# Routed experts: results scattered by token number from the experts' slots, and loaded plainly by the output stage

**Profile.** How to read it: one execution, slowest core, us unless ns; L and a number is a source line. 1 busy time by engine, 2 the same in 40 slices (tenths; PEclk the granted TensorE clock), 3 DMA queues, 4 the chain that set the end, 5 groups by cost and what they waited for, 6 DMA issues and landing times. The chain is left out here.

```text
span 5938.0 us, 66184 instructions
## 1 busy us (share of the span) xinstructions
PE 4886.5 (82%) x20680; PEld 2751.6 (46%) x20680; DVE 2404.1 (40%) x4770; ACT 1515.0 (26%) x3688; POOL 3472.2 (58%) x3393
## 2 busy tenths in 40 slices
PE   8999999420599997899778978468888888888888
PEld 5555558410355554455444544234444444444444
DVE  0012225897122222222222222355566556656654
ACT  2233335360133332333223323101111111111111
POOL 0000000006777777777777777477777777777773
PEclk9999999755799998999889989679999989999999
DMA  8887779982344433333223322333333322222310
GB/s 169 185 182 193 197 182 238 281 279 63 107 118 118 119 115 92 89 96 93 83 83 91 93 85 65 125 94 103 105 109 99 117 83 86 85 86 87 106 56 34
DMA packets 840396, 711.25 MB, mean 120 GB/s; under 512 B 596072, under 2 KB 681710, under 8 KB 836090
## 3 DMA queue, kind: packets, MB, share of 16 engines
q1 hardware_dynamic: 666362, 466.30, 28.8%
q0 software_dynamic: 109312, 139.69, 8.8%
q10 hardware_dynamic: 64512, 102.79, 5.0%
HBM read 440.11 MB, written 385.75 MB: 139 GB/s over the span
## 5 line engine op out<-in xcount | busy, mean ns | idle before, releaser
L1106 POOL DMA_INDIRECT y_ring<-ye,slots x1568 | 1581.5, 1009 | 477.6 <-issue 475.7
L435 POOL DMA_INDIRECT xe<-chunk,slots x1568 | 1543.5, 984 | 477.4 <-issue 477.4
L1139 PE MATMUL cp<-padded,taps_o 128*128 128x448 f32 x4032 | 1635.0, 563 | 62.5 <-DVE padded L1327 62.5
L1139 PEld LDWEIGHTS cp<-padded,taps_o 128*128 128x128 f32 x4032 | 785.1, 198 | 816.5 <-issue 782.3
L923 ACT ACTIVATE hid<-hid_ps,b_cols 128x448 f32<-128x448 f32 x1120 | 710.7, 635 | 1489.0 <-PE hid_ps L877 1391.7
L885 PE MATMUL y_ps<-hid,w_sb 128*128 128x448 f32 x2240 | 940.7, 565 | 0.4 <-DVE yt L948 0.4
L877 PE MATMUL hid_ps<-xt,w_sb 128*128 128x448 f32 x2240 | 891.1, 541 | 1.5 <-DVE xt L942 1.5
L515 POOL MEMSET zeros<- 98x512 f32 x1 | 0.5, 525 | 1108.8 <-POOLq L107 1108.8
L1205 ACT ACTIVATE outb<-cp,shift,s 128x448 f32<-128x448 f32 x224 | 162.3, 725 | 1749.4 <-PE cp L1139 1749.4
L885 PEld LDWEIGHTS y_ps<-hid,w_sb 128*128 128x128 f32 x2240 | 426.0, 201 | 339.9 <-issue 339.2
L1282 DVE SCALAR_TENSOR_TENSOR logits<-y_ring,gates,logits 128x128 f32<-128x128 f32 x1568 | 432.6, 346 | 337.4 <-DMA y_ring<-ye,slots 320.5
(11 more groups left out here) (195 smaller groups left out, 3629.8 us busy)
## 6 DMA issues: line engine op xcount, KB each, us to landing
xe<-zeros SPq DMA_DIRECT2D x16, 3920.0 KB
rows_in<-xe SPq DMA_DIRECT2D x280, 224.0 KB, 2.7
ye<-rows_out SPq DMA_DIRECT2D x280, 224.0 KB, 2.3
xin<-in_x_dram SPq DMA_DIRECT2D x256, 196.0 KB
conv<-rows ACTq DMA_DIRECT2D x256, 196.0 KB
pix<-conv SPq DMA_DIRECT2D x224, 224.0 KB, 5.1
xn<-hat SPq DMA_DIRECT2D x112, 448.0 KB, 4.4
chunk<-xn POOLq DMA_DIRECT2D x112, 448.0 KB, 3.9
```

The costliest lines, as they stand in the source:

```text
L435: pool.indirect_dma_start(out=self.xe[:, :], out_offset=bass.IndirectOffsetOnAxis(ap=self.slots[:, c, n * CHK + j:n * CHK + j + 1], axis=0 ...
L1106: pool.indirect_dma_start(out=y[ch][c][:, j * C:(j + 1) * C], out_offset=None, in_=ye[:, :], in_offset=bass.IndirectOffsetOnAxis(ap=slots[ ...
L1139: last = pe.matmul(cp[i % 2][:, 0:HB * W], taps[:, t, :], padded[b][:, img, hb * HB + kh:hb * HB + kh + HB, kw:kw + W], start=(t == 0), st ...
```

**Old kernel.**

| | before |
|---|---|
| median of 3 runs | 5926.7 us |
| the profiled execution's own time | 5939.78 us |
| its span | 5938.0 us |
| TensorE (PE) busy | 4886.5 us, 82% |
| GpSimd (POOL) busy | 3472.2 us, 58% |
| VectorE (DVE) busy | 2404.1 us, 40% |
| ScalarE (ACT) busy | 1515.0 us, 26% |
| DMA moved | 711.25 MB, mean 120 GB/s |

**Task.**

```python
x = conv7x7_depthwise(input) + dw_bias            # 32 x 128 x 56 x 56
xf = layernorm(x over C).reshape(T, C); logits = xf @ Wg + bg
topv, topi = top_k(logits, 2); wts = softmax(topv)
# by falling wts[:, 0]: each expert keeps its first cap tokens
buf[slot] = x of the token; y = gelu(buf @ W1 + b1) @ W2 + b2
moe = sum over the two choices of y[slot] * gate  # 0 where not kept
x1 = input + x + layer_scale * moe
# layer 1
a_h, a_w = attention(row and column means of x1)  # 8 channels inside
out = silu(bn(conv3x3(x1 * a_w * a_h)))
```

**Change tried.** Each row of `xe` gets two words behind its 128 channels: the token's row number, and its first expert. VectorE makes of them the row of the result (T added for a second choice) and stores it as one more word of the row in `ye`. In the output stage GpSimd goes through the slots in 18 rounds of 8 experts, 896 slots each, from a table of starts: it loads a group plainly, copies the row numbers out, and scatters with 7 indirect DMAs to `yt`, which is laid out by choice and token. Rows with a number out of bounds go nowhere. A chunk of the output stage is loaded plainly from `yt` once as many rounds have landed as a second table says. `yt` is filled with zeros during the expert stage, and the output stage keeps two output buffers in place of four.

```diff
+ROW = C + 2
+YROW = C + 1
+NOWHERE = 1.0e9
+GROUP = 7 * 128
+FILL_ROUNDS = 16
...
-    def load(self, pool, n):
+    def number(self, pool, n):
 
         g, ch = divmod(n, NCHK)
         i = n % self.RING
-        pool.dma_start(self.chunk[i][:], self.xn[g * 128:(g + 1) * 128, ch * CHK * C:(ch + 1) * CHK * C]
-                       ).then_inc(self.chunk_in[i], 16)
+        pool.tensor_scalar(self.chunk[i][:, :, C], self.ids[:, ch * CHK:(ch + 1) * CHK], float(g * 128 * KT), None, ALU.add)
+        pool.tensor_scalar(self.chunk[i][:, :, C + 1], self.first_expert[:, n * CHK:(n + 1) * CHK], 0.0, None, ALU.add
+                           ).then_inc(self.numbered, 1)
...
         pool.wait_ge(self.chunk_in[i], (turn + 1) * 16)
+        if n + 1 < self.chunks:
+            self.number(pool, n + 1)
+        pool.wait_ge(self.numbered, n + 2)
         if n + self.RING - 2 < self.chunks:
             self.load(pool, n + self.RING - 2)
         for j in range(CHK):
                 pool.indirect_dma_start(
                     out=self.xe[:, :],
                     out_offset=bass.IndirectOffsetOnAxis(ap=self.slots[:, c, n * CHK + j:n * CHK + j + 1], axis=0),
-                    in_=self.chunk[i][:, j * C:(j + 1) * C], in_offset=None,
+                    in_=self.chunk[i][:, j, :], in_offset=None,
                     bounds_check=limit, oob_is_err=False).then_inc(self.scattered[i], 16)
...
+class Results:
+
+
+    RING = 3
+
+    def __init__(self, nc, ctx, s, ye, yt):
+        sb = lambda name, shape, dt=F32: ctx.enter_context(nc.sbuf_tensor(name, shape, dt))
+        sem = lambda name: ctx.enter_context(nc.semaphore(name))
+        self.ye, self.yt, self.cap, self.groups = ye, yt, s["CAP"], s["ROUNDS"] * E
+        self.last = s["FIRST"] + 2 * s["T"] - 1
+        self.starts = sb("starts", [128, self.groups], U32)
+        self.rows = [sb(f"result{i}", [128, CHK, YROW]) for i in range(self.RING)]
+        self.index = [sb(f"result_index{i}", [128, CHK], U32) for i in range(self.RING)]
+        self.rows_here = [sem(f"rows_here{i}") for i in range(self.RING)]
+        self.index_here = sem("index_here")
+        self.result_out = [sem(f"result_out{i}") for i in range(self.RING)]
+        self.rounds_out = sem("rounds_out")
+        self.cleared = sem("result_cleared")
+
+    def pad(self, pool):
+
+        pool.memset(self.rows[0][:], NOWHERE).then_inc(self.index_here, 1)
+        pool.wait_ge(self.index_here, 1)
+        for e in range(E):
+            at = e * (self.cap + GROUP) + self.cap
+            pool.dma_start(self.ye[at:at + GROUP, :].rearrange("(p k) c -> p k c", k=CHK), self.rows[0][:]
+                           ).then_inc(self.rows_here[0], 16)
+
+    def load(self, pool, q):
+
+        at = pool.value_load(self.starts[0:1, q:q + 1], min_val=0, max_val=E * (self.cap + GROUP) - GROUP)
+        pool.dma_start(self.rows[q % self.RING][:], self.ye[bass.ds(at, GROUP), :].rearrange("(p k) c -> p k c", k=CHK)
+                       ).then_inc(self.rows_here[q % self.RING], 16)
+
+    def turn_index(self, pool, q):
+
+        padded = 16 * E if q % self.RING == 0 else 0
+        pool.wait_ge(self.rows_here[q % self.RING], padded + 16 * (q // self.RING + 1))
+        pool.tensor_copy(self.index[q % self.RING][:], self.rows[q % self.RING][:, :, C]).then_inc(self.index_here, 1)
+
+    def landed(self, pool, q):
+
+        i = q % self.RING
+        pool.wait_ge(self.result_out[i], 16 * CHK * (q // self.RING + 1))
+        if q % E == E - 1:
+            pool.sem_inc(self.rounds_out, 1)
+
+    def put(self, pool, q, limit, q_end):
+
+        if q >= 2:
+            self.landed(pool, q - 2)
+        pool.memset(self.rows[(q + 1) % self.RING][:], 0.0).then_inc(self.cleared, 1)
+        pool.wait_ge(self.cleared, q + 1)
+        if q + 1 < q_end:
+            self.load(pool, q + 1)
+        pool.wait_ge(self.index_here, q + 2)
+        for j in range(CHK):
+            pool.indirect_dma_start(
+                out=self.yt[:, :],
+                out_offset=bass.IndirectOffsetOnAxis(ap=self.index[q % self.RING][:, j:j + 1], axis=0),
+                in_=self.rows[q % self.RING][:, j, 0:C], in_offset=None,
+                bounds_check=limit, oob_is_err=False).then_inc(self.result_out[q % self.RING], 16)
+        if q + 1 < q_end:
+            self.turn_index(pool, q + 1)
...
+                mine = scatter.first_expert[:, j0:j0 + JS]
+                do(dve.tensor_copy(mine, pick[0][:, 1, j0:j0 + JS]))
+                for e in range(2, E):
+                    do(dve.scalar_tensor_tensor(mine, pick[0][:, e, j0:j0 + JS], float(e), mine, ALU.mult, ALU.add))
...
+                    fold(most[:, 0:GR - 1], kept, ALU.max, first, GR - 1)
+                    do(dve.memset(rounds_needed, 1.0))
+                    do(dve.memset(most[:, GR - 1:GR], float(CAP)))
+                    for r in range(1, s["ROUNDS"]):
+                        do(dve.scalar_tensor_tensor(rounds_needed, most[:], float(r * GROUP), rounds_needed,
+                                                    ALU.is_gt, ALU.add))
+                    do(dve.tensor_copy(needed_out_rounds[:], rounds_needed))
+                    for r in range(s["ROUNDS"]):
+                        do(dve.tensor_scalar(fewer[:], spare[:], float(r * GROUP), float(CAP), ALU.add, ALU.min))
+                        do(dve.tensor_tensor(starts[:, r * E:(r + 1) * E], fewer[:], slot_zero[:], ALU.add))
...
+            results.pad(pool)
...
-                    sp.wait_ge(turned, t - RING + 1)
+                    sp.wait_ge(out_ready, t - RING + 1)
...
-                sp.dma_start(ye[bass.ds(e * CAP + q * NT, NT), :].rearrange("(p k) c -> p k c", k=BLOCKS),
+                sp.dma_start(ye[bass.ds(e * (CAP + GROUP) + q * NT, NT), :].rearrange("(p k) c -> p k c", k=BLOCKS),
...
+            def fill(e, q):
+
+                at = q * s["FIRST"] + e * per_turn
+                sp.dma_start(y_tok[bass.ds(at, per_turn), :].rearrange("(p a r) c -> p a (r c)", p=FP, r=4),
+                             zeros[:].unsqueeze(1).to_broadcast([FP, per_turn // (4 * FP), 4 * C])).then_inc(filled, 16)
+
+            sp.wait_ge(ident_set, 3)
+            for e in range(E):
+                turn(e, e, 0, True, False)
+            with sp.Fori(1, 1 + FILL_ROUNDS) as q:
+                for e in range(E):
+                    turn(q * E + e, e, q, False, False)
+                    fill(e, q)
+            with sp.Fori(1 + FILL_ROUNDS, TILES - 1) as q:
+                for e in range(E):
+                    turn(q * E + e, e, q, False, False)
+            for e in range(E):
+                turn((TILES - 1) * E + e, e, TILES - 1, False, True)
+            sp.wait_ge(filled, 16 * E * FILL_ROUNDS)
             for i in range(RING):
                 sp.wait_ge(tile_out[i], 16 * (TILES * E // RING))
 
...
-                dve.tensor_copy(rows_out[e % RING][0:TM, :, :], back_ps[0:TM, :, :]).then_inc(out_ready, 1)
+                dve.tensor_scalar(second[0:TM, :], rows_in[e % RING][0:TM, :, C + 1], float(e), float(s["T"]),
+                                  ALU.not_equal, ALU.mult).then_inc(second_set, 1)
+                dve.wait_ge(second_set, t + 1)
+                dve.tensor_tensor(rows_out[e % RING][0:TM, :, C], rows_in[e % RING][0:TM, :, C], second[0:TM, :], ALU.add)
+                dve.tensor_copy(rows_out[e % RING][0:TM, :, 0:C], back_ps[0:TM, :, :]).then_inc(out_ready, 1)
...
-    OUTS = 4
+    OUTS = 2
...
+            def load_y(g, ch, first):
+                if not first:
+                    sp.wait_ge(z_ready, (g - 1) * NCHK + ch + 1)
+                elif ch == NCHK - 1:
+                    sp.wait_ge(const_turned, 10)
+                sp.wait_ge(results.rounds_out, sp.value_load(needed[0:1, bass.ds(g * NCHK + ch, 1)], min_val=1,
+                                                             max_val=s["ROUNDS"]))
+                sp.dma_start(y_pair[ch], yt_v[bass.ds(g, 1), :, :, ch * CC:(ch + 1) * CC].rearrange("g p c d -> (g p) c d")
+                             ).then_inc(y_in[ch], 16)
 
...
-            limit = pool.to_reg(s["DROP"] - 1)
-
-            def pair(g, first):
-                for ch in range(NCHK):
-                    n = g * NCHK + ch
-                    if not first:
-                        pool.wait_ge(z_ready, n - NCHK + 1)
-                    if n >= 3:
-
-                        pool.wait_ge(tp_done, n - 2)
-                    if not first or ch == NCHK - 1:
-
-                        pool.wait_ge(y_in[(ch + 1) % NCHK], (g + (ch + 1) // NCHK) * (2 * CHK * 16))
-                    if first and ch == NCHK - 1:
-                        pool.wait_ge(const_turned, 10)
-                    if first:
-
-                        pool.memset(y_ring[:, ch * 2 * CC:(ch + 1) * 2 * CC], 0.0).then_inc(cleared, 1)
-                        pool.wait_ge(cleared, ch + 1)
-                    for j in range(CHK):
-                        for c in range(2):
```

(114 more changed lines are left out.)

**Predicted.** GpSimd's indirect DMA issue was taken to bound the output stage, with TensorE pacing after the change. From 5927 us, less 324 in the output stage, plus 95 in expert stage and routing: 5698, forecast as 5700 us, between 5590 and 5870.

**Outcome.** Slower: a run takes 14.9% more time than it did.

The kernel became slower: 6816.3 us, the median of 8 runs (6811.74 to 6819.35), against 5929.65 us before in the runs beside them. The ratio is 1.1493, with a 95% interval from 1.1481 to 1.1506.

What follows compares the result with a forecast made beforehand.

Steps and rivals of the forecast that it cites:

- The step that failed: Output stage: a round of eight groups frees 6.4 of the 112 chunks, and GpSimd waits for nobody downstream.
- GpSimd would need 11.2 us a group, 1610 us in all: Output stage: 1008 scatters take 1324 us; memset, load and index copy about 2 us a group; 1610 us in all.
- TensorE would then pace at about 107 us a pair: Output stage: TensorE takes 16 pairs at 107 us, 1712 us; the stage falls from about 2230 us to 1906.
- the expert stage and the routing would cost 95 us: Numbering and a wait add 0.8 us to each of 104 chunks, 80 us; table and first expert 15 us of routing.
- The zero fill and two output buffers: Strongest slower case: zeros delay scatters and tile loads by 200 us, buffers stall TensorE another 224 us; near 6120 us.
- the prediction's sum: Whole kernel: 5927 - 324 + 95 = 5698 us, the output stage's gain against the cost in expert stage and routing.

**Why the prediction was wrong.**

It forecast 5700 us, between 5590 and 5870, and faster with a chance of 0.83; 6816.3 us were measured, slower by 14.9%.

- **The step that failed** was that a round, 896 slots of each of the eight experts, frees 6.4 of the 112 chunks. That took the slots of all experts to fill evenly, at 140 a chunk. The table releases a chunk by the expert that is furthest along, and in these inputs the fullest expert fills at about 365 a chunk (by the reference's numbers on the host 59% of first weights are exactly 1, and ties go to the earlier token), so that after 43 chunks all but 120 of its 15680 slots are filled. The profile after shows two or three chunks released every 96 us, 41 in 17 rounds, with TensorE busy 210 of 500 us meanwhile; the 18th round released the other 71 at 5628 us, and they took the 1182 us that were left. This is the main cause. With the same groups in the order in which chunks need them, and each chunk released by its own count of groups, the kernel took 5818.59 us, 998 us less than the 6816.3 us. With the ties taken away by a factor in the exponential it took 5837.87 us, and the same factor in the kernel before gave 5935.42 us, no difference to its 5932.13 us.
- **That GpSimd would need 11.2 us a group, 1610 us in all,** was right in kind: 11.86 us were measured for a group, and the stage's indirect DMAs stretch from 3899.2 to 5625.9 us, 1727 us. The seven scatters took 9.0 us of a group, where 9.2 were forecast; memset, load and index copy took 2.9 us where 2 were estimated, 1.27 us of it a gap ahead of the load, whose address is read into a register there. The Trainium skill, Perfetto Trace Analysis, section "DMA Instruction — SWDGE (GPSIMD)", says that the profile's end of such an instruction is when its last descriptor is written, not when the data have moved. The trace agrees: from 4200 to 5200 us GpSimd's indirect DMA for results took 987 ns where the DMA share was 0.36, and 1000 ns with the groups in order of need, where it was 0.63; and in the change as made its data landed 2.3 us after the issue at the median.
- **That TensorE would then pace at about 107 us a pair, and the stage take 1906 us,** held where chunks were released in time. With the groups in order of need the stage took 1928 us (5817.6 less 3889.34), with the ties taken away 1940 us. By the loads of results with the groups in order of need, a pair of seven chunks took 109 us (4913.10 to 5568.01 us for six). TensorE was then busy 483 of 500 us at a clock of 0.98, against 430 at 0.92 before.
- **That the expert stage and the routing would cost 95 us,** 80 in GpSimd's period of a chunk and 15 in routing, came to 112 us: 97 in the period and 13 ahead of GpSimd's first pause. The period grew by 0.94 us instead of 0.8. The two numbering operations took 0.54 us of it; the rest is that the chunk's load takes 0.44 us longer to issue, which the prediction left out. With GpSimd's pause between chunks cut by 1.05 us the output stage began 104.6 us earlier.
- **The zero fill and two output buffers,** which were named as the strongest way to a slower kernel, cost little. The DMA share rose from 0.40 to 0.73 in the window from 1700 to 2200 us, and the expert stage still ended with GpSimd: the output stage's first load followed the start of GpSimd's last pause by 67.8 us, before the change by 66.6. With two output buffers and the groups in order of need TensorE idled for 17 of 500 us. At 14 banks a pair of images and 109 us a pair it fills about 64 banks in that time, so a stall of 1 us a bank would have been 64 us. The 200 us and 224 us feared for them did not come; the slower kernel came on another way, which the prediction did not name.

Even with the groups in order of need, where the failed step is mended, the kernel was only 1.9% faster than before (5818.59 us against 5932.13), and the profiled execution took 5817.6 us and not the 5698 us of the prediction's sum. Of these 120 us, 70 lie in the length of the output stage before, which the prediction took as 2230 us and which lasts 2160.6 us from its first load at 3777.43 us; 22 in the stage after (1928 instead of 1906), 17 in the expert stage and the routing, and 11 in the profiled execution before, whose span is 5938.0 us where the sum began at 5927.

**What to carry to other kernels.**

Where one table releases work by the maximum over queues that run in step, its pace is that of the fullest queue and not of the mean. So count on the real inputs how many slots each expert takes of each chunk, and how ties fall, before the saving in instructions is worth anything. If queues fill at unequal rates, go through them in the order in which the consumer needs them, and release each piece by its own count; here the two together were worth 998 us. When a consumer starves beside a busy producer, look at the issue times of the loads between them: bunches at a fixed interval name the rule that lets them through.

**What the runs showed of the hardware.**

An operation of GpSimd on 128 x 7 elements took 0.28 us in the expert stage; in the routing stage it took between 0.24 and 1.66 us. The timeline of the change there (columns as above):

```profile
1417.23 1.56 DVE L789 TENSOR_TENSOR logits<-scan 128x784 f32<-128x784 f32 x1
1418.01 0.91 POOL L431 TENSOR_SCALAR chunk<-ids 128x7 f32<-128x7 f32 x1
1418.83 0.87 DVE L791 COPY logits<-scan 128x784 f32<-128x784 f32 x1
1418.90 0.91 POOL L432 TENSOR_SCALAR chunk<-first_expert 128x7 f32<-128x7 bf16 x1
```

The first lies under an addition of VectorE that ends at 1418.79 us, the second under a copy that ends at 1419.70 us; both of GpSimd's end within 0.15 us of VectorE's. The same operation took 1.59 us under an addition of VectorE of 1.59 us, and ended 0.10 us behind it (1486.84 us against 1486.74). That agrees with the Trainium skill, SBUF — State Buffer, section "SBUF: two separate sides", by which the two engines share a pair of ports, and an instruction of either that uses the pair holds it to its end while the other engine is blocked; no run here separates it from another cause. It is small in this kernel, since only eight chunks are numbered in the routing stage.

More DMA traffic cost TensorE nothing that can be measured: it was busy 482.74 of 500 us at a clock of 0.98 with 142 GB/s moved (the change as made, behind its last round), and 482.74 of 500 us at 0.98 with 221 GB/s (the groups in order of need). A load of 896 KB of results landed 6.7 us after its issue at the median in the latter, and 6.9 us in the change as made; with the ties taken away, where six such loads go out in a row, it was 15.1 us.
